# An attention and mixture-of-experts kernel: reordered front, rows placed by an addition of zero, a later context load, another order table

## The chip, the cores and the metric

The kernel runs on the 8 cores of one Trainium2 chip. Each core takes four of the 32 batches and its own copy of the weights, and the cores exchange nothing. The metric is the device time of the slowest core in microseconds (us), lower is better, given as the median of a few runs. One further execution was recorded by the hardware profiler on every core; the rows below come from it. The engines are named as the profile names them: PE (TensorE), PEld (its weight loads), DVE (VectorE), ACT (ScalarE), POOL (GpSimd), SP (SyncE). SPq and ACTq are DMA issues on those engines.

## The reference

```python
x = x + tanh(g_xattn[0]) * cross_attention(layernorm(x), ctx_768, ctx_768, ...)
x = x + tanh(g_ffn[0]) * moe(layernorm(x), ...)
# x (32, 56, 128), ctx_768 (32, 1500, 96), float32 throughout
def cross_attention(query, key, value):     # 16 heads of 8
    q, k, v = query @ Wq + bq, key @ Wk + bk, value @ Wv + bv     # split into heads
    attn = softmax(einsum('bhqd,bhkd->bhqk', q, k) * 8 ** -0.5)
    return merge(einsum('bhqk,bhkd->bhqd', attn, v)) @ Wo + bo
def moe(x):                                 # 8 experts of 512, top 2
    gates = softmax(x @ Wg + bg); keep the two largest, divide by their sum
    h = gelu(einsum('btd,edh->bteh', x, W1) + b1)
    return einsum('bte,bted->btd', g, einsum('bteh,ehd->bted', h, W2) + b2)
```

## The kernel before

A core has 4 batches b of 56 query tokens (224 tokens, two token tiles of 112) and 1500 context rows each, cut into 12 key tiles of 125, taken in 3 groups g of 4 tiles. The work is made of jobs, and one hand-written order holds for all engines.

- **key** (b, g): PE projects a group of keys (two passes of 97x500, `key_job`, L1058 for the first two batches), ACT copies it to `key_h` (rounded, L646) and `key_full` (L654), POOL subtracts to get `key_l` (`split_low`, L559).
- **value** (b, g): PE projects four value tiles (8 passes, L1098), ACT copies (L681).
- **max** (b, i): PE scores 128 rows of (head, token) against 500 keys (L1087), DVE takes the row maximum (L797). In the first half of batch 0 one job is two of these (six such pairs, in two alternating bank pairs); all others are single and rotate over 3 banks.
- **row** (b, n): once all maxima of half n (8 heads) are in, DVE negates and merges them (L810), transposes 32x32 blocks (L815) and four copies lay them into row 96 of `q_quad`, for batch 0 on DVE (`place_row`, L822), later on ACT (L667). A score unit of that half cannot run before it.
- **score unit** u = (b, n, t), 24 in a batch, n outermost: PE (L1133, two passes) reads `keys` and `q_quad`, ACT takes the exponential (L740). Three banks: unit u waits for the exponential of unit u - 3. `q_quad` is made by POOL (`spread_quads`, L522), four instructions, one for each quarter of the heads.
- **weigh** (k): PE multiplies six units of probabilities with the values (48 small passes, L1148).
- **keys**: SP copies rows of `key_h` and `key_l` into `keys` with DMAs (`copy_key_rows`, L444). For batch 0, half n = 0: for each of the three groups six DMAs of 62.5 KB, needed by units 0, 4 and 8; then for half n = 1 six of 187.5 KB, needed by unit 12: 24 issues in one queue. Batch 1's follow in the same queue.
- **round** ("c"): ACT rounds a third of the context of batch 2 or 3 (L676). It needs that batch's context load. Batch 2's is issued from ACT (L731) ahead of unit 0, into the space of batch 0's context.

`FRONT` lists the jobs ahead of unit 0. `WORK[b]` has one string for each of the 24 steps of batch b: the jobs behind that score unit (m max, v value, k key, r row, w weigh, c round, and letters for the first token tile's tail). All engines walk FRONT and WORK in order, so a wait on one job holds what stands behind it on that engine. Before FRONT, PE runs six warm-up matmuls (L1242), the transposes of the normalised x (L1248), the query projections (L1254) and the first two key groups. POOL's order is written out by hand: the two roots of the layer norm (L499), ones for the values (L535), `spread_heads(0, 1)` (L508), `split_low` of groups 0 and 1, `q_low`, `split_low` of group 2, `spread_quads(0)`, `spread_heads(1, 0)` and so on. The second matrix product of the experts and the second token tile follow the last unit.

## Time and profile before

| | us |
|---|---|
| median of 3 runs | 134.46 (132.67 to 134.53) |
| the profiled execution | 132.51 |
| its span on the slowest core (core 2) | 130.7 |
| spans of the 8 cores | 128.5 to 130.7 |

The page of the profile gives the busy time of each engine over the span and in 40 slices, the queues and the DMA issues. A timeline row gives the start, the length, the engine and line, what is written and read, the shapes and the count of merged instructions, and in brackets the idle time before it with what ended it. The chain of waits is the chain of work that ended last. Start times count from the first instruction of the core.

### The profile page before, as it was taken

How to read it: one execution, taken by the hardware profiler on the slowest of the kernel's cores; microseconds unless marked ns; L12 is line 12 of the kernel's file. 1: busy time of each engine (PE TensorE's matmuls, PEld its weight loads, DVE VectorE, ACT ScalarE, POOL GpSimd, SP SyncE). 2: the span in 40 equal slices, each digit the busy share in tenths (PEclk: the TensorE clock that was granted, in tenths of full speed). 3: DMA queues.
4: the chain of work that ended last, by engine and by line, in shares of the span. 5: the costliest groups of instructions: out<-in, count | busy, mean ns of one | idle time of the engine just before them, and what ended most of it. 6: DMA issues, size and time to landing. Idle time of an engine off the chain costs nothing.

```text
span 130.7 us, 3795 instructions; the slowest of 8 cores (128.5 to 130.7 us)
## 1 busy us (share of the span) xinstructions
PE 122.2 (94%) x1480; PEld 107.7 (82%) x1480; DVE 87.6 (67%) x200; ACT 88.1 (67%) x195; POOL 53.4 (41%) x70
## 2 busy tenths in 40 slices
PE   5899977699999999999999999999999899999980
PEld 5757936679788898988889898889999799999980
DVE  5839978299898887865856892595753476585440
ACT  3258587498889789998879779988666931178000
POOL 5449687028999969685294010005000012200000
PEclk9999999999999999999999999999999999999997
DMA  4992459995999579968949995890000000000000
GB/s 95 207 250 49 99 89 246 216 198 118 207 225 189 161 145 193 225 147 197 311 150 196 238 206 109 218 380 15 0 0 5 0 0 3 5 18 0 0 0 23
DMA packets 5632, 16.77 MB, mean 128 GB/s; under 512 B 1327, under 2 KB 2956, under 8 KB 5614
## 3 DMA queue, kind: packets, MB, share of 16 engines
q1 hardware_dynamic: 5214, 15.68, 50.2%
q10 hardware_dynamic: 400, 0.85, 2.6%
q8 instruction: 12, 0.20, 0.6%
q14 instruction: 6, 0.05, 0.1%
HBM read 7.15 MB, written 0.11 MB: 56 GB/s over the span
## 4 chain that ended last, share of the span: by engine, by line
PE 80%; SPq 5%; DMA 5%; DVE 4%; issue 1%; POOL 1%; ACT 1%; POOLq 0%
PE work_ps L1133 17%; PE pv_ps L1148 16%; PE work_ps L1087 12%; PE work_ps L1220 11%; PE work_ps L1236 11%; PE misc_ps L1098 5%; SPq L444 5%; DMA keys<-key_h 5%; DVE keys L980 2%; PE misc_ps L1064 1%; PE misc_ps L1067 1%; PE misc_ps L1065 1%; POOL key_l L559 1%; PE misc_ps L1160 1%; PE pv_ps L1058 1%
## 5 line engine op out<-in xcount | busy, mean ns | idle before, releaser
L797 DVE TENSOR_REDUCE part_max<-work_ps 128x1 f32<-128x500 f32 (+1 forms) x78 | 51.9, 710 | 18.0 <-PE work_ps L1087 17.5
L740 ACT ACTIVATE prob_all<-work_ps 125x448 f32<-125x448 f32 x96 | 46.9, 548 | 10.4 <-PE work_ps L1133 9.5
L1133 PEld LDWEIGHTS work_ps<-q_quad,keys 97*125 97x125 f32 x192 | 30.7, 187 | 8.8 <-issue 3.5
L1133 PE MATMUL work_ps<-q_quad,keys 97*125 97x224 f32 x192 | 35.2, 283 | 2.5 <-DMA keys<-key_h 1.8
L1087 PE MATMUL work_ps<-key_h,q_h 128*128 128x500 f32 x84 | 30.6, 412 | 0.0
L1148 PE MATMUL pv_ps<-prob_all,val_gelu 125*17 125x112 f32 x768 | 21.5, 260 | 0.0
L1148 PEld LDWEIGHTS pv_ps<-prob_all,val_gelu 125*17 125x17 f32 x768 | 17.4, 97 | 2.7 <-issue 0.8
L559 POOL TENSOR_TENSOR key_l<-key_full,key_h 128x500 fp32r<-128x500 f32 x12 | 15.0, 1260 | 8.0 <-ACT key_full L654 7.5
L1220 PE MATMUL work_ps<-x2T,w 128*128 128x112 f32 x128 | 16.4, 275 | 0.0
L1087 PEld LDWEIGHTS work_ps<-key_h,q_h 128*128 128x128 f32 x84 | 14.2, 191 | 2.2 <-issue 1.3
L1220 PEld LDWEIGHTS work_ps<-x2T,w 128*128 128x128 f32 x128 | 15.3, 192 | 0.0
L499 POOL TENSOR_TENSOR rstd<-var_eps,minus_half 112x1 f32<-112x1 f32 x4 | 2.2, 550 | 24.0 <-DVE var_eps L782 24.0
L1098 PE MATMUL misc_ps<-query_w,ctx_gelu 97*125 97x128 f32 x88 | 11.4, 272 | 0.0
L1098 PEld LDWEIGHTS misc_ps<-query_w,ctx_gelu 97*125 97x125 f32 x88 | 10.6, 187 | 0.2
L532 POOL TENSOR_TENSOR lexp<-euler,logit 112x8 f32<-112x8 f32 x2 | 3.3, 1650 | 15.9 <-DVE logit L881 15.9
L931 DVE SCALAR_TENSOR_TENSOR x_out<-work_ps,gates_all,x_out 112x128 f32<-112x128 f32 x16 | 5.6, 350 | 6.2 <-PE work_ps L1236 5.8
L522 POOL TENSOR_TENSOR q_quad<-q_mix,query_w 96x224 fp32r<-96x224 f32 x16 | 8.5, 559 | 1.1 <-ACT q_mix L725 1.1
L569 POOL TENSOR_TENSOR ctx_l<-ctx_gelu,ctx_h 97x500 fp32r<-97x500 f32 x6 | 7.5, 1256 | 2.1 <-ACT ctx_h L676 2.1
L547 POOL TENSOR_TENSOR key_h<-key_full,zero 128x500 fp32r<-128x500 f32 x6 | 6.1, 1018 | 5.5 <-ACT key_full L654 5.5
L681 ACT ACTIVATE val_gelu<-misc_ps 125x512 f32<-125x512 f32 x11 | 6.6, 600 | 2.5 <-PE misc_ps L1098 2.4
L1236 PE MATMUL work_ps<-w,ctx_gelu 128*112 128x128 f32 x64 | 8.0, 274 | 0.1
L667 ACT ACTIVATE q_quad<-max_rows 1x128 fp32r<-1x128 f32 (+1 forms) x24 | 7.0, 294 | 1.0 <-DVE max_rows L815 0.6
(121 smaller groups left out, 141.9 us busy)
## 6 DMA issues: line engine op xcount, KB each, us to landing
keys<-key_h SPq DMA_DIRECT2D x28, 187.5 KB, 4.0
w<-W_dram SPq DMA_DIRECT2D x8, 512.0 KB, 8.3
keys<-key_l SPq DMA_DIRECT2D x14, 187.5 KB, 4.1
ctx_gelu<-ctxT_dram SPq DMA_DIRECT2D x2, 562.5 KB, 6.6
keys<-key_h SPq DMA_DIRECT2D x12, 62.5 KB, 2.9
ctx_gelu<-ctxT_dram SPq DMA_DIRECT2D x3, 187.5 KB, 4.4
ctx_gelu<-ctxT_dram ACTq DMA_DIRECT2D x1, 562.5 KB, 6.5
keys<-key_l SPq DMA_DIRECT2D x6, 62.5 KB, 2.7
```

Source lines behind the costliest of these rows:

```text
L522: last = nc.gpsimd.tensor_tensor(out=q_quad[b % 2][0:3 * QR, g].rearrange("p (h q) -> p h q", q=NQ), in0=q_mix[:, g:g + 1, tokens].to_broa ...
L559: nc.gpsimd.tensor_tensor(out=key_l[b % 2][:, tiles].rearrange("c t p -> c (t p)"), in0=key_full[:, i % NG], in1=key_h[b % 2][:, tiles].re ...
L569: nc.gpsimd.tensor_tensor(out=ctx_l[:, i % 2], in0=ctxT[b % 2][:, GT * g:GT * g + GT].rearrange("c t p -> c (t p)"), in1=ctx_h[:, i % 2].b ...
L667: last = nc.scalar.activation(row_place(b, n, k), row_block(n, k), ACT.Copy)
L740: nc.scalar.activation(prob_of(u), scores_ps[0:KP, u % SB, 0:HALF], ACT.Exp, scale=SCALE).then_inc(exp_done, 1)
L797: nc.vector.reduce_max(part_max[:, m0:m1, g], max_banks(b, i), AX_X).then_inc(max_reduced, 1)
L1087: last = mm(banks[:, m - m0], q_h[b % 2][:].rearrange("p h q -> p (h q)")[:, m * P:(m + 1) * P], key_h[b % 2][:, GT * g:GT * g + GT], star ...
L1098: last = mm(bank[0:KP, t * D:(t + 1) * D], ctxT[b % 2][:, GT * g + t], wv_rows, start=True, stop=True)
L1133: last = mm(scores_ps[0:KP, u % SB, (g % 2) * QN:(g % 2 + 1) * QN], keys[0:KS, b % 2, g, t], q_quad[b % 2][0:KS, g], start=True, stop=True)
L1148: last = mm(pv_ps[VW * j:VW * j + VC, r * PQ:(r + 1) * PQ], val[b % 2][:, t, J * r + j, :], prob_of(u)[:, j * PQ:(j + 1) * PQ], start=(t = ...
L1220: last = mm(bank[:, sl * TP:(sl + 1) * TP], w1[:, e, sl * P:(sl + 1) * P], x2T[:, t * TP:(t + 1) * TP], start=True, stop=True)
L1236: last = mm(second_bank(k), gelu[t][:, e, sl * TP:(sl + 1) * TP], w2[:, e, sl * D:(sl + 1) * D], start=(sl == 0), stop=(sl == SL - 1))
```

## The change

- The front has another order: the first value group comes ahead of the first maxima, the second key group behind the first pair, the second query projection behind the second pair. The banks change to match. The first key group is projected in two halves around the first transpose; the seventh warm-up matmul is dropped and the others have 192 columns in place of 208, in another bank.
- POOL's second root waits for the first `norm_apply`; the value ones are written later; `q_quad` is signalled after two and after four of its instructions.
- The query weights load in two DMAs, the value part separately.
- Batch 0's rows are placed by `tensor_tensor` with a broadcast zero in place of `tensor_copy`.
- Batch 2's context is issued behind the exponential of unit 3.
- WORK is new in all four batches. In batch 0, 17 max jobs instead of 13 stand ahead of unit 12, and the first round is at step 9 instead of 10.

```diff
-    FRONT = [("max", 0, 0), ("query", 1), ("max", 0, 1), ("key", 0, 2), ("max", 0, 2), ("value", 0, 0),
-             ("max", 0, 3), ("select",), ("max", 0, 4), ("value", 0, 1), ("max", 0, 5), ("value", 0, 2),
+    FRONT = [("value", 0, 0), ("max", 0, 0), ("key", 0, 1), ("max", 0, 1), ("query", 1), ("max", 0, 2), ("key", 0, 2),
+             ("max", 0, 3), ("value", 0, 1), ("max", 0, 4), ("select",), ("max", 0, 5), ("value", 0, 2),
              ("key", 1, 0), ("row", 0, 0), ("key", 1, 1)]
-    WARM, WARM_COLS = 6, 208
+    FRONT_BANKS = {("key", 0, 0): "pv", ("value", 0, 0): "second", ("key", 0, 1): "pv", ("key", 0, 2): "second",
+                   ("value", 0, 1): "pv", ("key", 1, 0): "first", ("key", 1, 1): "pv"}
+    WARM, WARM_COLS = 6, 192
     WORK = [
-        ("mm", "vmm", "m", "", "vmm", "m", "kmm", "", "", "rw", "mmmcc", "v", "m", "m", "cmk", "mmwm", "",
-         "mm", "k", "m", "mrmw", "mm", "", "mk"),
-        ("mm", "", "mw", "m", "m", "vm", "mmc", "vcm", "m", "rm", "wm", "mm", "k", "", "cmm", "vmwr", "m",
-         "m", "km", "", "m", "w", "m", "mm"),
-        ("", "km", "", "mw", "", "mm", "a", "wr", "dmm", "m", "", "v", "mm", "m", "pw", "my", "", "mm", "vm",
-         "", "r", "w", "", "vm"),
-        ("m", "m", "w", "m", "m", "t", "m", "m", "rw", "", "lh", "hg", "", "w", "g", "gh", "gg", "h", "h", "",
-         "w", "s", "h", "bh")]
+        ("m", "m", "mvmm", "m", "vm", "m", "", "mkm", "mm", "rc", "wm", "mmvmcm", "", "", "w", "", "mmm", "",
+         "km", "", "mr", "mwc", "mm", "mkm"),
+        ("", "m", "km", "mrwm", "m", "mcvm", "mm", "wmmm", "", "km", "", "", "mmcvmrm", "", "cwm", "mvmm",
+         "m", "", "kmm", "", "", "rw", "m", "mm"),
+        ("km", "", "w", "mm", "", "vm", "", "", "w", "a", "m", "m", "dm", "w", "p", "m", "mm", "", "vm", "",
+         "r", "wm", "", "vym"),
+        ("", "m", "tm", "wl", "", "mmm", "", "w", "ghr", "", "h", "h", "", "g", "w", "", "gh", "hg", "h", "",
+         "g", "w", "s", "hb")]
 ...
                 for g in range(QUADS):
-                    last = nc.gpsimd.tensor_tensor(
+                    half = nc.gpsimd.tensor_tensor(
 ...
-                last.then_inc(q_quad_ready, 1)
+                    if g % 2:
+                        half.then_inc(q_quad_ready, 1)
 ...
-            for t in range(TILES):
-                root(0, t)
+            root(0, 0)
+            pool.wait_ge(ln_done[0], 1)
+            root(0, 1)
             pool.wait_ge(query_w_loaded, 16)
-            value_ones(0)
-            value_ones(1)
 ...
             split_low(0, 2)
+            value_ones(0)
+            value_ones(1)
             spread_quads(0)
 ...
-            act.dma_start(query_w[:], query_in).then_inc(query_w_loaded, 16)
+            first, end = QUERY_AT["wv"]
+            act.dma_start(query_w[:, 0:first], query_in[:, 0:first]).then_inc(query_w_loaded, 16)
+            act.dma_start(query_w[:, first:end], query_in[:, first:end]).then_inc(wv_loaded, 16)
 ...
-                if job == ("value", 0, NG - 1):
-                    act.wait_ge(k_projected, NG)
-                    act.dma_start(ctxT[0][0:KD], ctxT_in[2][0:KD].rearrange("c (t p) -> c t p", p=KP)
-                                  ).then_inc(ctx_loaded[0], 16)
 ...
+                if u == 3:
+                    act.wait_ge(k_projected, NG)
+                    act.wait_ge(val_done, NG)
+                    act.dma_start(ctxT[0][0:KD], ctxT_in[2][0:KD].rearrange("c (t p) -> c t p", p=KP)
+                                  ).then_inc(ctx_loaded[0], 16)
 ...
                 for k in range(P // RB):
-                    last = nc.vector.tensor_copy(row_place(0, n, k), row_block(n, k))
+                    zeros = zero[RB * k:RB * k + 1].rearrange("p (m c) -> p m c", c=1).to_broadcast([1, MH - n, RB])
+                    last = nc.vector.tensor_tensor(row_place(0, n, k), row_block(n, k), zeros, ALU.add)
                 last.then_inc(rows_placed, 1)
 ...
-                    if n == 0:
-                        pe.wait_ge(q_quad_ready, b + 1)
+                    pe.wait_ge(q_quad_ready, 2 * b + n + 1)
 ...
-                mm(pv_ps[:, 0:WARM_COLS], warm[:, 0:P], warm[:, 0:WARM_COLS], start=True, stop=True)
+                mm(max_ps[:, MB - 1, 0:WARM_COLS], warm[:, 0:P], warm[:, 0:WARM_COLS], start=True, stop=True)
 ...
             pe.wait_ge(key_w_loaded, 16)
+            first_key_half(0)
             transpose_x(0)
-            keep_warm()
+            first_key_half(1)
             project_queries(0)
-            key_job(0, 0)
             transpose_x(1)
-            key_job(0, 1)
```

`first_key_half(n)` is new: 250 of the 500 columns of key group 0, the first half behind the waits for its context and for the ones row, the second with the signal that `key_job` gave.

## Rows read from the trace of the kernel before

**Rows 1.** The page, part 1: busy us (share of the span) xinstructions.
```profile
PE 122.2 (94%) x1480; PEld 107.7 (82%) x1480; DVE 87.6 (67%) x200; ACT 88.1 (67%) x195; POOL 53.4 (41%) x70
```

**Rows 2.** Timeline of PE, slowest core: first maxima, units 0, 4 and 12.
```profile
8.98 0.70 PE L1087 MATMUL work_ps<-key_h,q_h 128*128 128x500 f32 x2
...
18.96 0.45 PE L1133 MATMUL work_ps<-q_quad,keys 97*125 97x224 f32 x2 [0.70 <-DVE q_quad L822]
...
23.89 0.48 PE L1133 MATMUL work_ps<-q_quad,keys 97*125 97x224 f32 x2 [1.82 <-DMA keys<-key_h]
...
31.52 0.46 PE L1133 MATMUL work_ps<-q_quad,keys 97*125 97x224 f32 x2
```

**Rows 3.** Timeline of PE on core 4: unit 12.
```profile
31.09 0.48 PE L1133 MATMUL work_ps<-q_quad,keys 97*125 97x224 f32 x2 [1.17 <-DMA keys<-key_h]
```

**Rows 4.** Chain of waits, slowest core (start us, us, what): landing, two jobs, end.
```profile
17.85 6.00 DMA keys<-key_h
...
25.25 0.45 PE work_ps L1087 x2
...
28.32 1.27 PE pv_ps L1148 x48
...
127.07 0.35 DVE x_out L931
```

**Rows 5.** Chain of waits of core 4: last key copy for unit 12, end.
```profile
26.81 4.24 DMA keys<-key_h
...
126.68 0.35 DVE x_out L931
```

**Rows 6.** Timeline of DVE, slowest core, up to the placed row.
```profile
7.77 0.62 DVE L992 TENSOR_TENSOR q_h<-q_full,query_w 128x448 fp32r<-128x448 f32 x1
9.72 7.22 DVE L797 TENSOR_REDUCE part_max<-work_ps 128x2 f32<-128x1000 f32 x6 [1.33 <-PE work_ps L1087]
...
17.53 1.28 DVE L822 CAST q_quad<-max_rows 1x128 fp32r<-1x128 f32 x4
```

**Rows 7.** Line 822, two stretches: count, ns min/median/max, first to last start.
```profile
L822 DVE CAST q_quad<-max_rows x1: 581/581/581, 17.5 to 17.5; 1x128 fp32r<-1x128 f32 x1
...
L822 DVE CAST q_quad<-max_rows x3: 220/220/223, 18.1 to 18.6; 1x128 fp32r<-1x128 f32 x3
```

**Rows 8.** Timeline of POOL, slowest core, the operations beside rows 6.
```profile
7.81 1.38 POOL L508 TENSOR_TENSOR q_h<-q_full,query_w 128x448 fp32r<-128x448 f32 x1 [1.40 <-DVE q_full L987]
9.62 2.47 POOL L559 TENSOR_TENSOR key_l<-key_full,key_h 128x500 fp32r<-128x500 f32 x2 [0.43 <-ACT key_full L654]
...
15.01 2.12 POOL L522 TENSOR_TENSOR q_quad<-q_mix,query_w 96x224 fp32r<-96x224 f32 x4 [1.08 <-ACT q_mix L725]
17.09 0.94 POOL L508 TENSOR_TENSOR q_h<-q_full,query_w 128x448 fp32r<-128x448 f32 x1
```

**Rows 9.** Timeline of ACT, slowest core: first rounded keys, batch 2's context load.
```profile
8.25 0.59 ACT L646 ACTIVATE key_h<-pv_ps 128x500 fp32r<-128x500 f32 x1 [1.42 <-PE pv_ps L1058]
...
16.63 0.37 ACTq L731 DMA_DIRECT2D ctx_gelu<-ctxT_dram  x1
```

**Rows 10.** The page, part 5: maxima, exponentials (busy us, mean ns of one).
```profile
L797 DVE TENSOR_REDUCE part_max<-work_ps 128x1 f32<-128x500 f32 (+1 forms) x78 | 51.9, 710 | 18.0 <-PE work_ps L1087 17.5
L740 ACT ACTIVATE prob_all<-work_ps 125x448 f32<-125x448 f32 x96 | 46.9, 548 | 10.4 <-PE work_ps L1133 9.5
```

**Rows 11.** The page, part 6: batch 2's context load (KB, us to landing).
```profile
ctx_gelu<-ctxT_dram ACTq DMA_DIRECT2D x1, 562.5 KB, 6.5
```

**Rows 12.** Timeline of SP: first of 24 key copies; the 24th, merged with the next.
```profile
10.90 0.59 SPq L444 DMA_DIRECT2D keys<-key_h  x1
...
26.19 4.06 SPq L444 DMA_DIRECT2D keys<-key_h  x2
```

**Rows 13.** Line 444 between 10.8 and 14.6, slowest core: time to landing.
```profile
DMA to landing us min/median/max: 2.0/2.0/2.0
```

**Rows 14.** Stretch 24:28: five engines' busy us, PEclk, DMA share, GB/s.
```profile
24.00:28.00 4.00, 4.00 (x26) 3.34 (x27) 2.37 (x4) 2.89 (x6) 0.00 (x0) 1.00 0.94 196
```

More of the change, by code:

```diff
@@ L215, in gated_xattn_moe @@
         query_w_loaded = sem("query_w_loaded")
+        wv_loaded = sem("wv_loaded")
         later_loaded = sem("later_loaded")
@@ L326, in jobs_after @@
             return steps[units[u][0], u % STEPS]
-        order = [("key", 0, 0), ("key", 0, 1)] + FRONT
+        order = [("key", 0, 0)] + FRONT
         for u in range(len(units)):
@@ L713, in _ @@
             key_job(0, 0)
-            key_job(0, 1)
-            act.wait_ge(q_projected, 2)
-            nc.scalar.activation(q_full[:, TP:TOK], query_bank(1), ACT.Identity, bias=bq_c
-                                 ).then_inc(q_copied[1], 1)
-            for t in range(TILES):
-                act.wait_ge(q_copied[t], 1)
-            nc.scalar.activation(q_round[:], q_full[:], ACT.Copy).then_inc(q_rounded, 1)
-            for job in FRONT:
+            for job in FRONT:
+                if job == ("query", 1):
+                    act.wait_ge(q_projected, 2)
+                    nc.scalar.activation(q_full[:, TP:TOK], query_bank(1), ACT.Identity, bias=bq_c
+                                         ).then_inc(q_copied[1], 1)
+                    for t in range(TILES):
+                        act.wait_ge(q_copied[t], 1)
+                    nc.scalar.activation(q_round[:], q_full[:], ACT.Copy).then_inc(q_rounded, 1)
                 if job == ("select",):
@@ L1052, in key_job @@
                     pe.wait_ge(ctx_part[g], 16)
-                    if g == 0:
-                        pe.wait_ge(ctx_ones_loaded, 32)
                 elif b == 1 and g == 0:
@@ L1067, in key_job, with first_key_half @@
                     mm(bank[:, 0:CK], wk_h[:], ctx_l[:, i % 2], start=False, stop=True).then_inc(k_projected, 1)
+            def first_key_half(n):
+                half = slice(n * GT // 2, (n + 1) * GT // 2)
+                if n == 0:
+                    claim(("key", 0, 0))
+                    pe.wait_ge(ctx_part[0], 16)
+                    pe.wait_ge(ctx_ones_loaded, 32)
+                last = mm(bank_of(("key", 0, 0))[:, n * CK // 2:(n + 1) * CK // 2], wk_rows, ctxT[0][:, half],
+                          start=True, stop=True)
+                if n == 1:
+                    last.then_inc(k_projected, 1)
             def max_job(b, i):
@@ L1093, in value_job @@
                 if (b, g) == (0, 0):
-                    pe.wait_ge(query_w_loaded, 16)
+                    pe.wait_ge(wv_loaded, 16)
                 if b >= 2 and g == 0:
@@ L1105, in select_quads @@
                 pe.wait_ge(q_split, 1)
-                pe.wait_ge(*read_of(("key", 0, 1)))
+                pe.wait_ge(*read_of(("key", 0, 2)))
                 for g in range(QUADS):
@@ L1260, in _ @@
             pe.wait_ge(key_w_loaded, 16)
+            first_key_half(0)
             transpose_x(0)
-            keep_warm()
+            first_key_half(1)
             project_queries(0)
-            key_job(0, 0)
             transpose_x(1)
-            key_job(0, 1)
             def do(job):
```

2 lines of the change are left out of this document (removed).

## The prediction, written before the changed kernel ran

> **What bounds the kernel now.** I read the page first: PE is busy for 122.2 of 130.7 us [rows 1]. So a change of order can win only PE's idle time, or work that PE does twice. The PE timeline then shows where the idle time of the slowest core lies. There are 0.70 us ahead of unit 0, which waits for DVE's placed row, and 1.82 us ahead of unit 4, which waits for key rows [rows 2]. On core 4 unit 12 waits 1.17 us for the second half's key rows [rows 3]. The chain of waits shows that nothing is lost behind unit 12 that differs between cores: from unit 12 to the last DVE instruction it is 127.07 - 31.52 = 95.55 us on core 2 and 126.68 - 31.09 = 95.59 us on core 4 [rows 2 to 5]. That is the key to the sum. Everything this change can do to the front shows as the start of unit 12, and behind that stands a constant.
>
> The start of unit 12 has four possible setters, and I price each: PE's own work, DVE's maxima, the queue of key copies, and ACT, which exponentiates and now also waits for a context load.
>
> **The front up to unit 0.** Today the first maxima start at 8.98, behind ACT's first rounded keys, done at 8.25 + 0.59 = 8.84, though their queries are ready at 7.77 + 0.62 = 8.39 [rows 2, 6, 9]. The first key group now runs ahead of the query path, so the queries alone set the first maxima. That POOL's second root now waits for the first `norm_apply` shortens the query path by something that no row here shows; I cost it at nothing inside the bounds. I put the first maxima at 8.25, a gain of 0.7; the ends are 0.3 (a late first half of the keys delays the transpose) and 0.9. PE loses nothing by that, since the value group fills the wait. Behind it DVE is the limit: six pair maxima in 7.22 us, then a merge and a transpose, so that the first copy starts at 17.53 [rows 6]. The first maxima reach DVE 9.72 - 8.98 = 0.74 us after their start, now at 9.0. Two small gaps in the new order, 0.1 behind the first pair and 0.1 ahead of the last, which stands behind eight selection matmuls, and 17.53 - 9.72 - 7.22 = 0.59 for merge and transpose make 9.0 + 7.22 + 0.2 + 0.59 = 17.0 for the start of the placing.
>
> **Placing the row.** The four casts take 1.28 us [rows 6], but only because the first takes 581 ns and the others 220 [rows 7]. It starts at 17.53 while POOL's `spread_heads` runs until 17.09 + 0.94 = 18.03 [rows 8], and ends 0.08 behind that. A `tensor_tensor` of this size is not in the trace. Below it lies the cast's 220 ns; above it the 620 ns for 448 elements of the same kind [rows 6]. I take 0.28 us, near the lower end because 128 elements are far fewer than 448, so 4 x 0.28 = 1.1 and, with no blocking, unit 0 at 17.0 + 1.1 + 0.15 = 18.25 (0.15 is today's 18.96 - 17.53 - 1.28). That is 0.7 earlier than 18.96. The quarters of `q_quad` come later than before: POOL starts them at about 15.5 in place of 15.01, behind the later selection and the value ones. The signal after two quarters is what covers that, 15.5 + 1.06 = 16.6; without it unit 0 would still have its quarters at 17.6, so it is worth nothing by itself here.
>
> The blocking is a real question, because the new form too has two inputs in SBUF. Rows show that: while DVE builds `q_h` with such an instruction from 7.77 to 8.39, POOL's `spread_heads`, started at 7.81, takes 1.38 us, where the undisturbed one takes 0.94 [rows 6, 8]. One POOL operation held up by the remaining 0.5 us of DVE's is just that difference. I take one such wait of 0.15 us for the placing, since the quarter in progress at 17.0 ends near 17.15: unit 0 at 18.4. The Trainium skill (SBUF — State Buffer, "Who interferes with whom") says that a DVE instruction with two SBUF inputs contends with a GpSimd instruction that reads SBUF, the later one being blocked for the whole of the other. By that rule the addition would be no escape from what held up the cast, and could lose more than the one wait taken here. The trace agrees as far as the 1.38 beside the 0.94 [rows 8].
>
> **From unit 0 to unit 12, PE.** Today it is 31.52 - 18.96 - 1.82 = 10.74 us without the stall at unit 4 [rows 2]. The new table puts four more maxima ahead of unit 12, 4 x 0.225 = 0.9 us [rows 4], so 11.64, and unit 12 at 18.4 + 11.64 = 30.0 if nothing stalls. These four are gone behind it: 95.55 - 0.9 = 94.65 us remain.
>
> **The same for DVE.** 17 maxima at 0.66 us make 11.2 (the page's mean of 710 ns holds the six pairs of 7.22 in total: (78 x 0.710 - 7.22) / 72 = 0.67, [rows 6, 10]), and the second row as the first, 0.59 + 1.1, with a small item of 0.2 adds 1.9. PE can be three banks, 2.0 us, ahead. So DVE allows unit 12 at about 18.9 (half a microsecond behind unit 0) + 11.2 + 1.9 - 2.0 = 30.0. It is level with PE, and the empty steps behind unit 12 let it recover.
>
> **The key copies.** `spread_heads` ends at 9.1, 0.1 earlier, and `split_low` of group 0, 1.24 us, follows at once in place of idling 0.43 us for ACT's `key_full` [rows 8]: the first issue moves from 10.90 [rows 12] to 9.1 + 1.24 = 10.3. The 24 issues took 26.19 - 10.90 = 15.3 us [rows 12]. With batch 2's context load away (it was issued at 16.63, [rows 9]) the copies of group 1, last issued at 10.3 + 11 x 15.3 / 23 = 17.6, land in 2.0 us as the first six did, and not in 6.0 as the last of them did [rows 4, 13]. That is 19.6 against a unit 4 that starts near 21.7. **The 1.82 us at unit 4 go.** But they don't come back whole, since unit 12 is next. Its last copy is issued at 25.6 and needs 4.24 without a context load beside it [rows 5]: 29.85, in time. Now the load is beside it. Unit 3's exponential ends near 21.9, and 562.5 KB run from then on, against six copies of 187.5 KB. Together that is 1.69 MB from about 23.4. At the 196 GB/s of a stretch that was 94% full [rows 14] it is 1.69 / 0.208 = 8.1 us at full share, ending at 31.5. So unit 12's keys land between 29.85 and 32.2 (4.24 and the whole load of 0.5625 / 0.208 = 2.7 behind it less a little that is done first). I take 31.0, the middle.
>
> **ACT.** The first round waits for the load, at step 9 instead of 10. Issued at 21.9 and 6.5 us long [rows 11], it lands at 28.4. ACT is there at 26.8: on PE unit 9 lies 3.7 us ahead of unit 12 (a weigh group of 1.27, five maxima, a value group, the units, [rows 4]), so at 26.3 at the earliest, and its exponential follows. Behind the round stand the exponentials of units 10 and on, at 548 ns each [rows 10]. Unit 13 needs the one of unit 10: 28.4 + 0.6 + 0.55 = 29.55. Unit 15 needs that of unit 12, behind two exponentials, a value copy and another round: 28.4 + 3.35 = 31.75, where PE would come at 31.0 + 1.7 = 32.7, behind a weigh group and two units. ACT idles for 1.6 us, covered until the load lands later than 29.4.
>
> **The rest.** Only the order changes in the other WORK tables, and PE is busy without a gap, as in 24 to 28 [rows 14]. I cost them at nothing: what hides DVE, ACT and POOL there is PE's saturation. A misplaced job would cost some tenths; I leave 0.5 in the range. The split load of the query weights is 0.4 of an ACT issue and off the path. The dropped warm-up matmul lay in PE's wait for the transposed x.
>
> **Sum.** Unit 12 at 31.0, end at 31.0 + 94.65 = 125.65 against 127.07: 1.4 us less on the slowest core, 1.1 less than core 4's 126.68. The profiled execution took 132.51, so it would take about 131.1. The median of the runs shown is 134.46, 1.95 above that execution, and my figure follows the median: 134.46 - 1.4 = **133.1**.
>
> **Rivals.**
> - *The keys land in time* (chance 0.27). Unit 12 starts at 30.0, where PE and DVE put it: 2.4 us less, 132.1. For it: the copies are ahead of the load in their own queue, and the copy of 187.5 KB took 4.24 with the DMA engines full [rows 5, 14]. Against it: the bytes, as summed. With a better placing still it passes 2%.
> - *The collision has only moved* (0.15). Keys at 32.2, end at 126.85, gain 0.2: 134.3. The stall of unit 4 is then found again ahead of unit 12. For it: the load stretched the landing from 2.0 to 6.0 [rows 4, 13].
> - *The context comes too late for ACT, and the kernel is slower* (0.10). The load shares the DMA engines with the key copies. If it lands at 31.4, 9.5 us after its issue, unit 15 starts at 34.75, which puts unit 12's equivalent at 33.05 and the end at 127.7: 0.6 slower, 135.1. It decides from a landing at 30.8. Against it: 6.5 us today with copies beside it [rows 11].
> - *The addition blocks POOL and is blocked by it in turn* (0.08), by the contention rule. The four additions then wait for the rest of a quarter (0.2), a quarter (0.56), `spread_heads` (0.94) and a `split_low` (1.24) [rows 8]: 17.0 + 1.1 + 2.9 = 21.0, unit 0 at 21.1, unit 12 at 32.7, the gain 0 to 0.2 and the copies of batch 1 late: 134.6.
>
> The likeliest case keeps 0.40: keys at 30.4 to 31.6, 132.5 to 133.7.
>
> **Range and chances.** From the good case with another 0.9 for the front's bounds and the spread of the medians (131.2) to the slower case (135.2). A measurement tells about 2% here, 2.7 us. Faster by over 2% needs unit 12 below 29.7, the better part of the first rival and of the front's bounds: 0.17. Slower by over 2% would need an end at 129.8, beyond every case above, so 0.05. Within 2%: 0.78.
>
> **What would show each step.** The first pair maxima near 8.25 and unit 0 near 18.4. No DMA wait at unit 4, group 1's landing near 2 us. A first addition longer than the others if POOL reads at that time, all four alike if not. Unit 12's idle time with its releaser: DMA if the collision moved, DVE or ACT otherwise. ACT's idle ahead of the first round, about 1.6 us. From unit 12 to the end 94.65 us. The prediction is wrong if that stretch grows by over 0.5 us, or if unit 4 still waits.

## The result and the profile after

The changed kernel took 142.45 us (median of 4 runs, 141.71 to 143.19) against 133.56 (median of 4, 132.42 to 134.53). The ratio is 1.080, with a 95% interval of 1.0745 to 1.085: **8% slower**. In some executions of any of these kernels the cores of a die run slower than in the others (two executions of the kernel before took 149 us), and since every ratio and interval here leaves such executions out, it is not the quotient of the medians beside it. The profiled execution took 141.71 us with a span of 139.5 on its slowest core, 6. I forecast 133.1 in a range of 131.2 to 135.2, a gain of 1.4 us on the 134.46 that I had for the kernel before.

The page, parts 1, 2 and 5, shows the same instructions with one group that was not there before. Line 829 is the addition that replaces the copies of line 822.

```profile
PE 128.0 (92%) x1480; PEld 113.7 (82%) x1480; DVE 93.2 (67%) x200; ACT 88.3 (63%) x195; POOL 53.4 (38%) x70
...
PEclk9999998569986999999999999999999999999999
...
L829 DVE TENSOR_TENSOR q_quad<-max_rows,zero 1x128 fp32r<-1x128 f32 (+1 forms) x8 | 8.1, 1013 | 0.1
```

Two things stand out against [rows 1]. Eight small additions take 8.1 us in all, a mean of 1013 ns, where one that nothing holds up takes 287 (below). And the clock line has two dips, at slices 7 to 9 and at slice 13; the kernel before had none. PE's busy time grew by 6 us with the same 1480 matmuls, so some of them ran slowly.

Core 7 is the easiest to read, since its front started undisturbed. DVE's timeline on core 7 answers to [rows 6]:

```profile
7.47 0.62 DVE L999 TENSOR_TENSOR q_h<-q_full,query_w 128x448 fp32r<-128x448 f32 x1
8.90 7.35 DVE L803 TENSOR_REDUCE part_max<-work_ps 128x2 f32<-128x1000 f32 x6 [0.81 <-PE work_ps L1104]
...
16.84 5.65 DVE L829 TENSOR_TENSOR q_quad<-max_rows,zero 1x128 fp32r<-1x128 f32 x4
...
33.14 2.54 DVE L829 TENSOR_TENSOR q_quad<-max_rows,zero 1x96 fp32r<-1x96 f32 x4
```

Up to 16.84 the front does what I had worked out: the maxima reach DVE at 8.90 (I had 9.0) and the placing starts at 16.84 (17.0). Then the placing takes 5.65 us in place of 1.28, and the second row, which I had costed like the first, takes 2.54. Taken one by one (line 829 in short stretches of core 7; count, ns, first to last start), the first, the third and the fourth of the first row read:

```profile
L829 DVE TENSOR_TENSOR q_quad<-max_rows,zero x1: 554/554/554, 16.8 to 16.8; 1x128 fp32r<-1x128 f32 x1
...
L829 DVE TENSOR_TENSOR q_quad<-max_rows,zero x1: 4214/4214/4214, 18.0 to 18.0; 1x128 fp32r<-1x128 f32 x1
...
L829 DVE TENSOR_TENSOR q_quad<-max_rows,zero x1: 287/287/287, 22.2 to 22.2; 1x128 fp32r<-1x128 f32 x1
```

Undisturbed, the addition takes 287 ns. The third takes 4214. POOL's timeline on core 7, beside it, answers to [rows 8]:

```profile
15.65 2.17 POOL L523 TENSOR_TENSOR q_quad<-q_mix,query_w 96x224 fp32r<-96x224 f32 x4 [0.80 <-ACT q_mix L730]
17.78 0.98 POOL L509 TENSOR_TENSOR q_h<-q_full,query_w 128x448 fp32r<-128x448 f32 x1
18.72 2.42 POOL L561 TENSOR_TENSOR key_l<-key_full,key_h 128x500 fp32r<-128x500 f32 x2
21.11 0.93 POOL L509 TENSOR_TENSOR q_h<-q_full,query_w 128x448 fp32r<-128x448 f32 x1
```

POOL runs from 15.65 to 22.04 without a gap, and the third addition ends at 22.2, just behind it. In the kernel before, POOL has a pause there (slowest core, behind the `spread_heads` that ends at 18.03), and three of the four casts of [rows 7] start in it:

```profile
18.67 2.47 POOL L559 TENSOR_TENSOR key_l<-key_full,key_h 128x500 fp32r<-128x500 f32 x2 [0.64 <-ACT key_full L654]
```

In the changed kernel the pause closed from both sides, here on core 7: ACT's copy to `key_full`, for which POOL waited, ends at 17.83 in place of 18.53, and POOL itself is later, its quarters of `q_quad` starting at 15.65 in place of 15.01. Either alone would have closed a pause of 0.64 us.

What DVE's delay does to PE is in PE's timeline and stretches on core 7 ([rows 2] and [rows 14] answer to them):

```profile
22.63 0.73 PE L1149 MATMUL work_ps<-q_quad,keys 97*125 97x224 f32 x2 [5.06 <-DVE q_quad L829]
...
36.83 1.07 PE L1104 MATMUL work_ps<-key_h,q_h 128*128 128x500 f32 x2 [1.31 <-DVE part_max L803]
37.74 0.81 PE L1149 MATMUL work_ps<-q_quad,keys 97*125 97x224 f32 x6
```

```profile
22.00:24.00 2.00, 1.37 (x5) 1.31 (x6) 0.63 (x3) 0.55 (x1) 0.04 (x1) 0.50 0.93 202
24.00:26.00 2.00, 2.00 (x9) 1.83 (x9) 1.68 (x3) 1.18 (x3) 0.00 (x0) 0.50 0.98 192
```

Unit 0 starts at 22.63 after 5.06 us of idle PE. Behind that gap the granted clock is 0.50, the lower of its two levels (1.2 in place of 2.4 GHz), until near 26. Ahead of unit 12 PE waits 1.31 us more for DVE, which is behind by the second row. No wait for key rows is left, at unit 4 or elsewhere. Unit 12 starts at 37.74, and from there to the last DVE instruction it is 132.46 - 37.74 = 94.72 us on this core (I had 94.65).

Core 6, the slowest, lost 4.6 us more than core 7. Its PE timeline, a stretch behind unit 12 and the end of its chain of waits:

```profile
6.17 1.17 PE L1081 MATMUL pv_ps<-ctx_gelu,key_w 97*128 97x250 f32 x2 [0.65 <-DMA ctx_gelu<-ctxT_dram]
...
24.60 0.73 PE L1149 MATMUL work_ps<-q_quad,keys 97*125 97x224 f32 x2 [5.06 <-DVE q_quad L829]
...
40.91 1.44 PE L1149 MATMUL work_ps<-q_quad,keys 97*125 97x224 f32 x6
```

```profile
42.00:44.00 2.00, 2.00 (x42) 1.69 (x45) 0.15 (x1) 0.96 (x3) 1.70 (x2) 0.50 0.97 224
```

```profile
137.07 0.35 DVE x_out L938
```

The first half of the keys, which stands ahead of the transpose in PE's order, waits 0.65 us for its context and then runs slowly (1.17 us for two passes, 0.82 on core 7). This core was at unit 0 2.0 us later than core 7, and core 2, whose first half waited 1.42 us, 2.5 us later. From unit 0 to unit 12 core 6 takes 16.31 us and core 7 15.11. From unit 12 to the end it is 137.07 - 40.91 = 96.16 us on core 6, and 96.28 and 96.09 on cores 0 and 1; on the other five it is 94.70 to 94.72. All eight cores had the same wait of 1.31 us ahead of unit 12, but only on these three did the clock fall to 0.50 behind it. In each of the six executions of this kernel three to six cores show a mean granted clock of 0.963 or less.

### The profile page after: what moved, and what is told of

It is laid out like the page before. It is cut to its first block, busy times and chain, and to the rows that moved or that the text cites. A ratio compares the mean times of both kernels' runs of the same rounds, so it can differ in the third digit from the quotient of the medians.

```text
span 139.5 us, 3798 instructions; the slowest of 8 cores (134.8 to 139.5 us)
## 1 busy us (share of the span) xinstructions
PE 128.0 (92%) x1480; PEld 113.7 (82%) x1480; DVE 93.2 (67%) x200; ACT 88.3 (63%) x195; POOL 53.4 (38%) x70
## 4 chain that ended last, share of the span: by engine, by line
PE 82%; DVE 12%; DMA 3%; issue 1%; SPq 1%
PE work_ps L1149 16%; PE pv_ps L1164 14%; PE work_ps L1104 14%; PE work_ps L1236 10%; PE work_ps L1252 10%; DVE q_quad L829 6%; PE misc_ps L1115 6%; DVE part_max L803 4%; DMA ctx_gelu<-ctxT_dram 3%; PE pv_ps L1081 1%; PE misc_ps L1069 1%; PE work_ps L1115 1%; PE misc_ps L1072 1%; PE misc_ps L1070 1%; PE misc_ps L1176 1%
## 5 line engine op out<-in xcount | busy, mean ns | idle before, releaser
L1149 PE MATMUL work_ps<-q_quad,keys 97*125 97x224 f32 x192 | 34.4, 291 | 5.1 <-DVE q_quad L829 5.1
L1104 PE MATMUL work_ps<-key_h,q_h 128*128 128x500 f32 x84 | 33.5, 446 | 1.4 <-DVE part_max L803 1.3
L1164 PE MATMUL pv_ps<-prob_all,val_gelu 125*17 125x112 f32 x768 | 22.3, 266 | 0.0
L1164 PEld LDWEIGHTS pv_ps<-prob_all,val_gelu 125*17 125x17 f32 x768 | 18.2, 100 | 2.3 <-ACT prob_all L741 0.4
L1104 PEld LDWEIGHTS work_ps<-key_h,q_h 128*128 128x128 f32 x84 | 15.4, 201 | 4.6 <-DVE part_max L803 2.4
L946 DVE TENSOR_TENSOR ctx_gelu<-work_ps,later 128x448 f32<-128x448 f32 x8 | 5.0, 625 | 4.8 <-PE work_ps L1236 4.8
L829 DVE TENSOR_TENSOR q_quad<-max_rows,zero 1x128 fp32r<-1x128 f32 (+1 forms) x8 | 8.1, 1013 | 0.1
L686 ACT ACTIVATE val_gelu<-misc_ps 125x512 f32<-125x512 f32 x10 | 6.0, 601 | 3.3 <-PE misc_ps L1115 3.1
```

What stands on the lines that cost most here:

```text
L829: last = nc.vector.tensor_tensor(row_place(0, n, k), row_block(n, k), zeros, ALU.add)
L1104: last = mm(banks[:, m - m0], q_h[b % 2][:].rearrange("p h q -> p (h q)")[:, m * P:(m + 1) * P], key_h[b % 2][:, GT * g:GT * g + GT], star ...
L1149: last = mm(scores_ps[0:KP, u % SB, (g % 2) * QN:(g % 2 + 1) * QN], keys[0:KS, b % 2, g, t], q_quad[b % 2][0:KS, g], start=True, stop=True)
L1164: last = mm(pv_ps[VW * j:VW * j + VC, r * PQ:(r + 1) * PQ], val[b % 2][:, t, J * r + j, :], prob_of(u)[:, j * PQ:(j + 1) * PQ], start=(t = ...
```

## The experiments

Each is compared with the kernel before, run on the same chip in the same session; its median is given beside. But for the two of 149 us, the executions of the kernel before lay between 131.8 and 135.8.

### e1_after_copy: the changed kernel, rows placed by copies

```diff
-                    zeros = zero[RB * k:RB * k + 1].rearrange("p (m c) -> p m c", c=1).to_broadcast([1, MH - n, RB])
-                    last = nc.vector.tensor_tensor(row_place(0, n, k), row_block(n, k), zeros, ALU.add)
+                    last = nc.vector.tensor_copy(row_place(0, n, k), row_block(n, k))
```

> The changed kernel with the rows of batch 0 placed by tensor_copy again, all else as changed. Theory A (any DVE instruction that uses the path shared with POOL is held up while POOL runs one operation behind another; in the new order POOL runs from 15.65 to 22.04 on core 7 without a gap, where the old order had one from 18.03 to 18.67): the first four casts are held up nearly as long as the additions, unit 0 stays at 21 to 23, only the second row (casts of 96 elements at 245 ns, not held up in the kernel before) is quick, and the time is 139 to 142. Theory B (the addition with its two inputs alone is at fault): casts of 220 ns with one short wait, unit 0 near 18.2, time 132 to 134. Theory C (the new job tables lose the time whatever the placing): unit 0 early but the time still above 138.

138.94 us beside 132.89, ratio 1.047 (1.036 to 1.058). The timelines of DVE and PE on core 0, and line 828 in a short stretch:

```profile
16.78 5.43 DVE L828 CAST q_quad<-max_rows 1x128 fp32r<-1x128 f32 x4
...
34.11 1.02 DVE L828 CAST q_quad<-max_rows 1x96 fp32r<-1x96 f32 x4
```

```profile
L828 DVE CAST q_quad<-max_rows x2: 506/2337/4168, 17.3 to 17.8; 1x128 fp32r<-1x128 f32 x2
```

```profile
22.35 0.73 PE L1148 MATMUL work_ps<-q_quad,keys 97*125 97x224 f32 x2 [4.84 <-DVE q_quad L828]
```

In the new order a copy is held up as long as an addition (one of 4168 ns), so theory B falls: the addition is not the only culprit, POOL's unbroken run is. The casts of the second row, 96 elements, take 1.02 us as before; the additions took 2.54. The 3.5 us between 142.45 and 138.94 are that second row but for 0.2 us of the first (5.65 and 5.43): the wait of 1.31 us ahead of unit 12 is gone, and from unit 12 to the end it is 94.7 us on all eight cores, where three had 1.4 to 1.6 more. Since the new tables are in this run too, that stretch also shows that they cost nothing behind unit 12.

### e2_before_add: the kernel before, rows placed by additions

```diff
-                    last = nc.vector.tensor_copy(row_place(0, n, k), row_block(n, k))
+                    zeros = zero[RB * k:RB * k + 1].rearrange("p (m c) -> p m c", c=1).to_broadcast([1, MH - n, RB])
+                    last = nc.vector.tensor_tensor(row_place(0, n, k), row_block(n, k), zeros, ALU.add)
```

> The kernel before with only the placing changed to the addition of zero. Theory A and B: two additions fit into POOL's gap at 18.03 to 18.67, the third or fourth waits until POOL's run of split_low, split_low, spread_heads ends at 22.03; unit 0 at 22 to 22.6, PE idle for 4 us, the clock drops to its lower level for some us, time 136 to 140. If the additions find room between POOL's operations: unit 0 at 19.2 to 20, time 133.5 to 135. Theory C (tables at fault): no change, 133.6.

134.67 us beside 132.89, ratio 1.012 (1.004 to 1.020): slower, by less than 2%. On core 1, line 823 (the fourth addition), POOL, PE and a stretch of PE's clock:

```profile
L823 DVE TENSOR_TENSOR q_quad<-max_rows,zero x1: 1270/1270/1270, 18.7 to 18.7; 1x128 fp32r<-1x128 f32 x1
```

```profile
18.63 2.49 POOL L559 TENSOR_TENSOR key_l<-key_full,key_h 128x500 fp32r<-128x500 f32 x2 [0.64 <-ACT key_full L654]
```

```profile
22.00:26.00 4.00, 4.00 (x18) 3.74 (x18) 2.30 (x5) 1.80 (x5) 0.02 (x1) 0.50 0.79 182
```

The two middle additions (283 and 285 ns) fit into POOL's gap, as expected. The fourth waits 1 us and then gets in between two `split_low`, at 19.8, so the wait until 22.03 that I had put first did not come. PE waits 1.94 us for unit 0 on every core. Behind that wait the clock falls to 0.50 on this core and on cores 0, 3, 4 and 6, and stays at 1.00 on cores 2, 5 and 7.

### e3_after_reduce: the changed kernel, rows placed by a reduction with one input

```diff
-                    zeros = zero[RB * k:RB * k + 1].rearrange("p (m c) -> p m c", c=1).to_broadcast([1, MH - n, RB])
-                    last = nc.vector.tensor_tensor(row_place(0, n, k), row_block(n, k), zeros, ALU.add)
+                    last = nc.vector.tensor_reduce(row_place(0, n, k), row_block(n, k).rearrange("p m (c a) -> p m c a", a=1),
+                                                   AX_X, ALU.max)
```

> The changed kernel with the rows of batch 0 placed by tensor_reduce (a maximum over an axis of length one), one input in SBUF and the same kind of instruction as the maxima, which never were held up. Theory A: four instructions of about 0.28 us, none longer, unit 0 near 18.2 on an undisturbed core, no drop of the clock, and the rest of my sum is tested: unit 12 at 30 to 31, time 131.5 to 133.5. Theory C: time above 136 in spite of an early unit 0.

136.72 us beside 132.89, ratio 1.028 (1.021 to 1.034). DVE, PE, ACT and the chain of waits on core 7:

```profile
17.75 1.16 DVE L828 TENSOR_REDUCE q_quad<-max_rows 1x128 fp32r<-1x128 f32 x4
```

```profile
19.06 0.45 PE L1149 MATMUL work_ps<-q_quad,keys 97*125 97x224 f32 x2 [0.57 <-DVE q_quad L828]
...
33.95 1.60 PE L1149 MATMUL work_ps<-q_quad,keys 97*125 97x224 f32 x6 [2.97 <-DMA keys<-key_h]
```

```profile
22.29 0.38 ACTq L746 DMA_DIRECT2D ctx_gelu<-ctxT_dram  x1
...
29.27 0.62 ACT L681 ACTIVATE ctx_h<-ctx_gelu 97x500 fp32r<-97x500 f32 x1 [1.59 <-DMA ctx_gelu<-ctxT_dram]
```

```profile
27.27 6.64 DMA keys<-key_h
```

```profile
34.00:36.00 2.00, 2.00 (x18) 1.77 (x22) 0.00 (x0) 1.25 (x3) 2.00 (x3) 0.50 0.97 219
```

The placing is solved: four instructions in 1.16 us beside the same run of POOL. That is 5.7 us off the changed kernel (142.45 to 136.72). The rest of the expectation missed by 3 us: the last copy for unit 12 is issued at 27.27 and takes 6.64, unit 12 waits 2.97 us until 33.95, and the clock falls behind that wait. On four cores (0, 1, 2 and 6) it was unit 8 that waited, 1.72 to 2.54 us. Core 2 is one of them: it waited 1.77 us, its clock stayed at 1.00, and it ended 4.6 us ahead of core 7 (127.06 against 131.64). ACT's idle time ahead of the first round is 1.59 us on core 7, 0.24 to 1.50 on three others and nothing on four.

### e4_after_keep: the changed kernel, PE kept busy ahead of unit 0

```diff
+            pe.wait_ge(max_reduced, FIRST_PAIRS)
+            for i in range(14):
+                keep_warm()
             for u, (b, t, n) in enumerate(units):
```

> The changed kernel, additions kept, with 14 extra matmuls of 192 columns on PE ahead of unit 0, which fill its wait from about 17.6 to 22.4 and whose result nobody reads. If PE's idle 5 us are what drops the granted clock from 0.66 to 0.50 between 20 and 26: clock 1.00 there, the units behind unit 0 at full speed, 1.9 to 2.5 us less than the changed kernel, 139.5 to 140.5. If the clock falls for another reason: the same 142.

139.23 us, the median of two runs, 137.75 and 140.72, too few and too far apart for a verdict on the time, so it is read core by core. Stretch 20 to 28 on core 7, first of the changed kernel, then of this one:

```profile
20.00:28.00 8.00, 5.37 (x27) 5.01 (x28) 5.51 (x7) 2.88 (x7) 2.04 (x2) 0.62 0.83 176
```

```profile
20.00:28.00 8.00, 7.47 (x53) 6.88 (x52) 6.81 (x10) 4.01 (x9) 2.00 (x2) 1.00 0.74 161
```

Unit 0 starts at 22.60, as in the changed kernel, but the clock is 1.00 in place of 0.62. Core 7's last DVE instruction moves from 132.46 to 130.77, core 0's from 135.33 to 132.53. So it is PE's idle time that drops the clock here, and the drop costs 1.7 us on core 7 and 2.8 on core 0. The wait of 1.31 us ahead of unit 12 is still there, and behind it the clock fell on cores 0, 2 and 6.

### f1_reduce_ctx_front: e3 with the context load back ahead of unit 0

```diff
                 do(job)
+                if job == ("value", 0, NG - 1):
+                    act.wait_ge(k_projected, NG)
+                    act.dma_start(ctxT[0][0:KD], ctxT_in[2][0:KD].rearrange("c (t p) -> c t p", p=KP)
+                                  ).then_inc(ctx_loaded[0], 16)
...
-                if u == 3:
-                    act.wait_ge(k_projected, NG)
-                    act.wait_ge(val_done, NG)
-                    act.dma_start(ctxT[0][0:KD], ...
```

> The changed kernel with rows placed by tensor_reduce and, besides, batch 2's context load back ahead of unit 0 (behind the third value group). Theory: what is left of the loss in the kernel with tensor_reduce (136.72) is the collision of the late load with the key copies for units 8 and 12, waits of 1.7 to 3.0 us and the drop of the clock behind them. Then unit 4 waits again for 0 to 2 us, the copies for unit 12 land near 30, the wait there is under 1 us, the clock stays at 1.00 on most cores: 131.5 to 133.5. Rival (the new tables, with more maxima ahead of unit 12 and DVE full, lose it): 135.5 to 137.

132.65 us beside 133.57, ratio **0.9925 (0.987 to 0.998)**: the only version whose interval lies below that of no change, though by less than 2%. 4.1 us come back from e3 by the medians, 4.7 with each taken beside its own runs of the kernel before (3.8 above, 0.9 below). PE on core 0:

```profile
18.85 0.45 PE L1148 MATMUL work_ps<-q_quad,keys 97*125 97x224 f32 x2 [0.57 <-DVE q_quad L827]
...
22.40 0.48 PE L1148 MATMUL work_ps<-q_quad,keys 97*125 97x224 f32 x2 [0.18 <-DMA keys<-key_h]
...
31.33 0.91 PE L1148 MATMUL work_ps<-q_quad,keys 97*125 97x224 f32 x6
```

Unit 4 waits 0.2 to 1.5 us again, on six of the eight cores, and no core waits for key rows at unit 12. On core 5, where nothing stalls, unit 12 starts at 30.46, 11.78 us behind unit 0.

### f2_front_only: f1 with the old WORK tables

```diff
-    WORK = [("m", "m", "mvmm", "m", "vm", ...
+    WORK = [("mm", "vmm", "m", "", "vmm", ...
```

> As f1_reduce_ctx_front, and with the four WORK tables of the kernel before: of the change only the new front remains, with tensor_reduce. Theory: unit 0 0.5 earlier than before, unit 4 waits for what the earlier start gives, unit 12 for key copies that start 0.4 earlier: 132.0 to 133.0, 0 to 0.5 better than before. If the tables are what costs, it is over 2 us better than f1_reduce_ctx_front; if they help, f1 is up to 1 us better than this.

133.64 us beside 133.57, ratio 1.001 (0.996 to 1.006). The front by itself brings nothing. Unit 0 starts up to 0.6 us earlier than in the kernel before on six cores, 0.1 later on core 3 and 1.0 later on core 5, and with the old tables unit 12 waits again on six cores, five times for key copies (0.4 to 1.1 us). The new tables, with their four extra maxima ahead of unit 12, are 1.0 us ahead of this by the medians (133.64 against 132.65). The means of the runs differ by an estimated 0.7 us, with an uncertainty as large, so it is likely but not shown that they help. It is shown that they don't cost: theory C, the tables, falls as a cause of loss.

### f3_before_ctx_late: the kernel before with only the late load

```diff
-                if job == ("value", 0, NG - 1):
-                    act.wait_ge(k_projected, NG)
-                    act.dma_start(ctxT[0][0:KD], ...
...
+                if u == 3:
+                    act.wait_ge(k_projected, NG)
+                    act.wait_ge(val_done, NG)
+                    act.dma_start(ctxT[0][0:KD], ...
```

> The kernel before with only batch 2's context load issued behind the exponential of unit 3. Collision theory: no wait at unit 4, which wins 0 to 1.8 us, but unit 8 or 12 waits 2 to 4 us for key copies beside the load, with PE idle long enough that the clock falls on some cores: 135 to 138. If the load merely moves into a gap (what the change is built on): 131.5 to 133.

138.99 us beside 133.57, ratio 1.043 (1.035 to 1.051). PE and stretches on core 0:

```profile
34.27 0.76 PE L1134 MATMUL work_ps<-q_quad,keys 97*125 97x224 f32 x2 [3.97 <-DMA keys<-key_h]
```

```profile
32.00:34.00 2.00, 0.00 (x0) 0.00 (x0) 0.00 (x0) 0.00 (x0) 2.00 (x4) 0.50 1.03 228
```

No core waits at unit 4, and seven wait 3.1 to 5.3 us at unit 12. The late load trades a wait of under 2 us for one of 4, and the longer one drops the clock.

### f4_before_reduce: the kernel before, rows placed by a reduction

```diff
-                    last = nc.vector.tensor_copy(row_place(0, n, k), row_block(n, k))
+                    last = nc.vector.tensor_reduce(row_place(0, n, k), row_block(n, k).rearrange("p m (c a) -> p m c a", a=1),
+                                                   AX_X, ALU.max)
```

> The kernel before with only the placing changed, to tensor_reduce. The four copies take 1.1 in place of 1.28 us: unit 0 at most 0.15 earlier. Unit 4 and unit 12 wait for key copies that don't move, so no difference that can be measured: 132.7 to 133.1.

133.62 us beside 133.57, ratio 1.002 (0.998 to 1.007): nothing, as expected.

### g1_add_pool_yields: additions, early load, POOL waits for the first row

```diff
             spread_quads(0)
+            pool.wait_ge(rows_placed, 1)
             spread_heads(1, 0)
...
```

The load is moved as in f1.

> The changed kernel with the additions kept, batch 2's context load back ahead of unit 0, and POOL waiting for the placed row of half 0 before its spread_heads(1, 0), so that POOL is idle for the third and fourth addition. If only POOL's unbroken run blocks the additions: the first one or two wait for a quarter of q_quad, 554 ns each, the others take 287, unit 0 near 18.9 on an undisturbed core, the second row still slow (2.5 us instead of 1.0); 132.5 to 134.5, near f1_reduce_ctx_front (132.65). If the addition is slow in itself with these operands: over 138.

136.55 us beside 133.08, ratio 1.028 (1.018 to 1.037). DVE and POOL on core 2, PE on core 0:

```profile
17.39 1.72 DVE L829 TENSOR_TENSOR q_quad<-max_rows,zero 1x128 fp32r<-1x128 f32 x4
```

```profile
19.19 0.94 POOL L509 TENSOR_TENSOR q_h<-q_full,query_w 128x448 fp32r<-128x448 f32 x1 [0.82 <-DVE q_quad L829]
```

```profile
31.90 1.08 PE L1104 MATMUL work_ps<-key_h,q_h 128*128 128x500 f32 x2 [1.31 <-DVE part_max L803]
```

With POOL stopped for 0.82 us the four additions take 1.72 us in place of 5.65, and unit 0 waits 1.1 in place of 5.1. That is the direct proof for the first row. The time is 2 us over my figure: the second row, which is not protected, still costs PE its 1.3 us ahead of unit 12 on all eight cores. Behind that wait the clock falls to 0.50 on cores 1, 4, 6 and 7, and there it is 96.2 to 96.3 us from unit 12 to the end, against 94.7 on the others. Against f1 (132.65) the two rows of additions still cost 3.9 us.

### g2_add_ctx_front: the changed kernel with the early load

Its edit is that of f1, on the changed kernel with its additions.

> The changed kernel with only batch 2's context load put back ahead of unit 0, additions kept. With unit 0 held until 22.6 by the additions, the key copies are early enough wherever the load stands, so its place should matter little here: unit 0 at 22.6, the clock at its lower level behind it, 140 to 142. If the two losses simply add, it is 4 us better than the changed kernel, 138.

142.27 us beside 133.08: the changed kernel had 142.45. While the additions hold unit 0 to 22.6 or later, the place of the load is worth nothing that these runs show. The two losses cover each other.

### g3_transpose_first: f1 with the query path ahead of the key halves

```diff
-            first_key_half(0)
             transpose_x(0)
+            keep_warm()
+            project_queries(0)
+            first_key_half(0)
             first_key_half(1)
-            project_queries(0)
```

> f1_reduce_ctx_front with PE's first steps in the old order: transpose of x, one more warm-up matmul and the first query projection, and only then the two halves of the first key group. On core 7 of f1_reduce_ctx_front the first half waited 0.81 us for its context, PE came back at about half its speed (1.07 us for 250 columns twice, 0.60 elsewhere) and unit 0 started at 21.75 instead of 18.7. Here the wait for the context comes behind the query path: unit 0 between 18.3 and 19.3 on all cores, 131.5 to 132.6. If the slow start of a core had another cause: as f1_reduce_ctx_front, 132.65.

132.50 us beside 133.08, ratio 0.997 (0.994 to 1.001). Unit 0 starts at 18.8 to 19.3 on seven cores, where f1 had 21.75 and 20.06 on two; core 1 stayed at 20.56, with its key halves slow (1.90 us for both, 1.02 to 1.16 elsewhere) though they had not waited for the context. So the slow start has another cause than that wait, and it stays open. By the medians it is level with f1, and its interval still holds no change: the gain of this order is not shown.

### h1_reduce_keep12: e3 with eight extra matmuls ahead of unit 12

```diff
+                if u == KT:
+                    pe.wait_ge(max_reduced, FIRST_PAIRS + 17)
+                    for i in range(8):
+                        mm(max_ps[:, MB - 1, 0:WARM_COLS], key_w[:, 0:P], key_w[:, 0:WARM_COLS], start=True, stop=True)
                 score_unit(u)
```

> e3_after_reduce (changed kernel, rows placed by tensor_reduce, late context load) with eight extra matmuls of 192 columns, 2.7 us, ahead of unit 12, where PE waits 2 to 3 us for key copies; nobody reads their result. They wait for the 23 maxima scored so far. On cores 1, 3, 5 and 7 of e3_after_reduce PE idled there and the granted clock then stood at 0.50 for some 6 us. If that idle time is what drops it: clock 1.00 behind unit 12 on these cores, 2 to 3 us less on them, median 133.5 to 135 in place of 136.72; cores where unit 8 took the wait gain nothing. If the clock falls for the power of the chip as a whole: the same 136.7.

139.70 us beside 133.35 (137.89 to 141.10), so each run is longer than every run of e3 (136.54 to 136.94), and the expectation missed. The clock behind unit 12 (stretch 34 to 42) is indeed 1.00 on all eight cores, and from unit 12 to the end it is 94.8 us on all of them, where cores 3, 5 and 7 of e3 had 97.7 to 97.9: the drop behind a wait of 2.2 to 3.0 us costs about 3 us. But the wait that I added for the last maxima and the matmuls, here on core 0, lie on the path whole:

```profile
31.56 2.87 PE L1321 MATMUL work_ps<-key_w 128*128 128x192 f32 x16 [1.26 <-DVE part_max L803]
```

They start 1.26 us late and hold unit 12 until 34.13, also on the cores where the keys were there in time or where unit 8 had waited. Filling a gap helps only where the gap is longer than the filling.

## Why the prediction was wrong

**Right, on core 7.** The queries set the first maxima, 8.15 for a forecast of 8.25. The placing starts at 16.84 (17.0). An undisturbed addition takes 287 ns (280). Group 1's keys no longer hold unit 4. From unit 12 to the end it is 94.72 us (94.65), so the other WORK tables cost nothing there. With nothing blocked, PE takes 11.78 us from unit 0 to unit 12 (11.64), on core 5 of f1. ACT idles 1.59 us ahead of the first round in e3 (1.6), but both ends of that gap come 0.9 us later than forecast and four cores have no such gap, so luck has a part in it.

**The step that failed: "I take one such wait of 0.15 us for the placing".** I had read from [rows 8] that a two-input instruction and a POOL operation hold each other up, and I priced one wait for the rest of one quarter. In its place stand waits of 0.27, 0.27 and 3.9 us (554, 554 and 4214 ns less 287). My worst case had DVE and POOL taking turns, 2.9 us in all, 134.6, chance 0.08. (That figure was itself off: by its own terms unit 12 at 32.7 gives an end at 127.35, 0.3 us later than before and not a gain.) They did not take turns: the third addition was passed over at three boundaries between POOL's operations, on all eight cores alike (4211 to 4216 ns). What I should have read is POOL's timeline, not the one instruction: the casts had run in POOL's pause, and I had put the quarters of `q_quad` at 15.5 in place of 15.01 without asking what that does to the pause behind them. e1 shows that the old casts would have met the same run; g1 puts a pause back, and the additions fit.

**A term that was missing: the second row.** I costed it like the first, undisturbed, 1.1 us. It took 2.54 with POOL at work, where the casts took 1.02. In the gaps of DVE this would be hidden, but the four extra maxima had made DVE level with PE (my own sum, both 30.0), so it came out as 1.31 us ahead of unit 12. It is worth at most 3.5 us (e1) to 3.9 (g1 against f1), each with some tenths of the first row in it. That is more than its own 1.5, since the clock falls behind it on some cores, 1.4 to 1.6 us more, and the slowest core sets the time.

**A second missing term: the clock.** I counted a wait of PE as its own length. Behind 5.06 us of idle PE the granted clock stood at 0.50 for some 3.5 us on core 7, and e4 prices that at 1.7 us there and 2.8 on core 0. It also broke the step that I had called the key to the sum, the constant behind unit 12: on core 6 it was 96.16 us for 94.65, which is beyond the 0.5 us that I had named as a sign of being wrong. I had no row with such a drop: the 1.82 us at unit 4 in the kernel before left it at 1.00.

**A term that was mis-sized: the first maxima.** I gave them a gain of 0.7 us with 0.3 as the worst end. Six cores gained 0.2 to 0.8, but cores 2 and 6 came to their first maxima at 9.72 and 10.13, 0.7 and 0.8 later than in the kernel before, behind a first key half that waited for its context (1.42 and 0.65 us).

**A term that was mis-sized: the keys of unit 12.** In the changed kernel the additions hide it, so e3 has to be read. I took 31.0, with 32.2 as the upper end; core 7 had 33.91, and on four cores the wait came at unit 8 already, for which I had no term. I had let the queue of issues run at its old pace to 25.6, but with the load beside it the last issue came at 27.27, and its landing took 6.64 where I had 4.24 plus a share of the load. "The collision has only moved" was the right mechanism, at 0.15 and 134.3; alone it costs 5.4 us (f3). The rival that ACT would be the one to lose by the late load did not come.

**How it adds up.** On core 7 unit 12 starts at 37.74 in place of 31.0: 4.2 us later at unit 0, 1.3 for the second row and 2.2 for the rest of the way between the two, most of it the clock (1.7 by e4), less 1.0, since the keys no longer held it. Core 6 adds 2.0 us at unit 0, 1.2 more up to unit 12 and 1.4 behind it. Taken back one by one, from 142.45: placing without blocking 5.7 us (e3, 136.72), early load 4.1 us (f1, 132.65), and there the change stands 0.75% better than the kernel before. The order matters: undone alone, the late load is worth 0.2 us (g2), as unit 0 is then too late for the keys to be late.

The Trainium skill (SBUF — State Buffer, "Who interferes with whom") says that a DVE instruction with two SBUF inputs contends with a GpSimd instruction that reads SBUF, and that `tensor_reduce` never contends on trn2. The traces agree with both: 4214 ns for the addition beside POOL, and 1.16 us for the four reductions beside the same run of POOL in e3. It says that the later instruction is blocked for the whole of the other; here the measured wait was longer, the rest of one operation of POOL and three more. I cited the rule and then gave it a chance of 0.08.

## What to carry to other kernels

Before a DVE instruction with two SBUF inputs, or a copy that can be held up in the same way, is put on the critical path, look at POOL's timeline over the whole time it may wait: what counts is how long POOL runs without a pause, and a faster front can close the pause that the old order lived on. A row written by a `tensor_reduce` over an axis of length one costs the same 0.28 us and was not held up here. When a transfer is moved, sum the bytes that are due with it up to the next point that needs them, and to an idle gap of PE that drops the clock add what the slow stretch behind it costs (1.7 and 2.8 us on two cores here, behind a gap of 5.06; about 3 behind gaps of 2.2 to 3.0).

## What was unexpected of the hardware

- An addition waiting for POOL is not let in at each boundary between two POOL operations. It got in behind a quarter of `q_quad` (554 ns in all) and between two `split_low` in e2 (1270 ns), and was passed over at three boundaries in the changed kernel (4214 ns). A cast of 128 elements met the same (4168 ns), while each of the four casts of 96 elements took 245 to 249 ns in e1 with POOL at work beside them. What decides either stays open.
- Equal gaps on PE did not have equal effects. The gap of 1.94 us in e2 was followed by the lower clock on five cores and not on three, the one of 1.31 us in the changed kernel on three and not on five; one of 1.77 us in e3 on core 2 was not followed by it, one of 1.72 us on core 6 was.
- On core 6 the first key half ran slowly (1.17 us for two passes of 250 columns) though the granted clock reads 1.00 there. The wait for the context does not decide it: on cores 2, 4 and 5 the half waited 1.42, 0.90 and 0.81 us and took 0.66, and on core 6 of e3 it did not wait and took 1.17. What slows those matmuls stays open.
